# Attention on one core: the wide sums ahead of the low sums in each unit

## What was changed

In each unit the wide sums are issued ahead of the low sums. The crossed low sums now increment a semaphore of their own (`s_crossed`). An odd unit waits for the straight wide sums as before and also for the straight low sums of the unit before; an even unit waits for the crossed wide sums as before and also for the crossed low sums of the unit before.

```diff
@@
-        s_w2c, s_last = sem("s_w2c"), sem("s_last")
+        s_w2c, s_last, s_crossed = sem("s_w2c"), sem("s_last"), sem("s_crossed")
@@ low_sums
-                if not crossed:
-                    last.then_inc(s_pv, 1)
+                last.then_inc(s_crossed if crossed else s_pv, 1)
@@ the loop over units
                 if crossed and c >= 3:
-                    pe.wait_ge(s_straight, c // 2)
+                    pe.wait_ge(s_straight, min(c // 2, NC // 2))
+                    if c >= 5:
+                        pe.wait_ge(s_pv, c // 2 - 1)
                 elif c >= 4:
                     pe.wait_ge(s_ph, c // 2 - 1)
+                    pe.wait_ge(s_crossed, c // 2 - 1)
                 if c == 2:
                     pe.wait_ge(s_h, NG)
+                if 0 <= of_high < NC // 2:
+                    high_sums(of_high, crossed)
                 if of_low >= 0:
                     low_sums(of_low, crossed)
-                if 0 <= of_high < NC // 2:
-                    high_sums(of_high, crossed)
```

## The program it belongs to

```python
def _L0_attn_ref(feats):
    B, N, C = feats.shape                      # 8192 tokens of 64 numbers
    f = _l2norm(feats.reshape(B * N, C))
    scores = jnp.matmul(f, f.T) / TEMPERATURE  # 1.0
    attn = jax.nn.softmax(scores, axis=-1)
    feats_att = jnp.matmul(attn, f)
    ...
h = _L0_tok_ref(x, L0_tok_W)
h = _layernorm(h + _L0_attn_ref(h), axis=-1)
h = _layernorm(h + _L0_ffn_ref(h, ...), axis=-1)
```

## Baseline

| | before |
|---|---|
| median of 3 runs | 854.29 us (852.91 to 854.53) |
| the profiled execution | 853.86 us, span 851.8 us |
| TensorE matmul (PE) busy | 836.6 us, 98% of the span |
| VectorE (DVE) busy | 779.6 us, 92% |
| ScalarE (ACT) busy | 655.7 us, 77% |
| score matmuls (L566) | 6144, 376.1 us |
| wide sums (L583) | 4096, 275.1 us |
| low sums (L596) | 2048, 154.3 us |
| low parts on VectorE (L1088) | 512, 604.8 us |
| exponentials on ScalarE (L964) | 512, 519.6 us |

### One profiled run, no edit

One profiled execution on the slowest core, in us unless ns is written; L12 is line 12 of the kernel. 1 busy time (PEld: TensorE's weight loads), 2 busy tenths in 40 slices (PEclk: granted clock), 3 DMA queues, 4 the chain that ended last, 5 costly groups with the idle time before them and its releaser, 6 DMA issues.

```text
span 851.8 us, 33725 instructions
## 1 busy us (share of the span) xinstructions
PE 836.6 (98%) x14794; PEld 454.8 (53%) x14794; DVE 779.6 (92%) x920; ACT 655.7 (77%) x1303; POOL 182.3 (21%) x191
## 2 busy tenths in 40 slices
PE   9999999999999999999999999999999999999995
PEld 6454556655555555555555555555555555556663
DVE  3888999999999999999999998999989999999995
ACT  0278888888888888888888888788878788877874
POOL 1165910000400000000000000000000299958323
PEclk9999999999999999999999999999999999999998
DMA  9993150000000000000000000000000000000112
GB/s 288 347 219 70 27 90 3 3 2 2 3 2 3 3 2 3 2 3 3 2 3 2 2 3 3 3 2 2 3 2 3 3 2 3 3 3 4 27 28 51
DMA packets 31586, 26.22 MB, mean 31 GB/s; under 512 B 12552, under 2 KB 29456, under 8 KB 31440
## 3 DMA queue, kind: packets, MB, share of 16 engines
q1 hardware_dynamic: 22912, 15.54, 7.7%
q10 hardware_dynamic: 8464, 8.52, 3.3%
q0 software_dynamic: 64, 0.01, 0.0%
HBM read 17.77 MB, written 2.10 MB: 23 GB/s over the span
## 4 chain that ended last, share of the span: by engine, by line
PE 89%; DVE 5%; DMA 2%; issue 2%; ACT 1%; POOLq 0%; SPq 0%; DVEq 0%; POOL 0%; ACTq 0%
PE ps L566 37%; PE ps L583 26%; PE ps L596 13%; PE ps L669 3%; PE ps L768 3%; DVE ring L1088 3%; PE ps L474 2%; DMA ring<-in_x_dram 2%; PE ps L478 1%; PE ps L610 1%; PE ps L682 1%; PE ps L641 0%; DVE ring L1253 0%; PE ps L763 0%; DVE stat L1059 0%
## 5 line engine op out<-in xcount | busy, mean ns | idle before, releaser
L1088 DVE TENSOR_TENSOR ring<-ring 128x1024 f16<-128x1024 f32 x512 | 604.8, 1231 | 33.4 <-ACT ring L964 32.2
L964 ACT ACTIVATE ring<-ps 128x1024 f32<-128x1024 f32 x512 | 519.6, 1021 | 120.8 <-PE ps L566 120.5
L566 PE MATMUL ps<-big 64*64 64x512 f16 x6144 | 376.1, 375 | 1.3 <-ACT ring L964 0.9
L583 PE MATMUL ps<-ring,both_f 64*64 64x512 bf16 x4096 | 275.1, 384 | 0.0
L566 PEld LDWEIGHTS ps<-big 64*64 64x64 f16 x6144 | 176.4, 106 | 160.5 <-ACT ring L964 5.5
L583 PEld LDWEIGHTS ps<-ring,both_f 64*64 64x64 f16 x4096 | 119.2, 106 | 106.7
L596 PE MATMUL ps<-ring,both_f 64*64 64x512 f16 x2048 | 154.3, 376 | 0.1
L964 ACT ACTIVATION_READ_ACCUMULATOR ring<-ps 128x1 f32 x512 | 101.3, 198 | 0.0
L394 POOL TENSOR_SCALAR stat<-stat 128x16 f32<-128x16 f32 (+2 forms) x4 | 2.9, 723 | 444.0 <-DVE stat L1137 443.8
L596 PEld LDWEIGHTS ps<-ring,both_f 64*64 64x64 f16 x2048 | 59.8, 107 | 51.8 <-issue 2.0
L927 ACT ACTIVATE ring<-ps,b1s 128x512 f32<-128x512 f32 x64 | 40.5, 684 | 17.1 <-PE ps L669 16.9
(11 more groups left out here) (190 smaller groups left out, 545.6 us busy)
## 6 DMA issues: line engine op xcount, KB each, us to landing
ring<-in_x_dram ACTq DMA_DIRECT2D x6, 1024.0 KB, 14.8
ring<-in_x_dram SPq DMA_DIRECT2D x6, 1024.0 KB, 21.7
big<-big SPq DMA_DIRECT2D x16, 128.0 KB, 2.4
out_dram<-h SPq DMA_DIRECT2D x14, 128.0 KB, 2.4
both_f<-in_x_dram ACTq DMA_DIRECT2D x1, 1024.0 KB, 22.8
both_f<-in_x_dram SPq DMA_DIRECT2D x1, 1024.0 KB, 22.7
big<-in_x_dram SPq DMA_DIRECT2D x1, 1024.0 KB, 24.4
big<-in_x_dram ACTq DMA_DIRECT2D x1, 1024.0 KB, 14.0
```

What stands on the lines that cost most here:

```text
L566: last = mm(bank(SLOT_BANK[slot_of(s)] + r)[m:m + 64, :], of_k[r][:, 128 * k + m:128 * k + m + 64], of_q[r][:, q0 + 512 * r:q0 + 512 * r + ...
L583: last = mm(bank(sums_bank(s // NT) + half)[m:m + 64, :], fs[64 * r:64 * r + 64, s % NT, m:m + 64], probs[64 * r:64 * r + 64, s % 8, :].bi ...
L964: a(probs[:, s % 8, :], bank(SLOT_BANK[slot_of(s)], 2), ACT.Exp, accum_out=rowsum[:, s:s + 1]).then_inc(s_pr, 1)
L1088: tt(probs_lo[:, s % 8, :], probs[:, s % 8, :], probs[:, s % 8, :].bitcast(BF16)[:, 1:2 * QC:2], ALU.subtract).then_inc(s_lo, 1)
```

## Expected

The prediction took TensorE to bound the attention loop at 2.62 us a unit with no gap. Unchanged TensorE work and moved releases summed to 0 us, within about 1 us, giving 854.2 us, range 851.0 to 857.5.

## Timing with the edit

Slower: a run takes 0.69% more time than it did.

| | before | after |
|---|---|---|
| median of 5 runs | 854.29 us (852.91 to 854.89) | 859.05 us (858.73 to 862.10) |
| the profiled execution, its span | 853.86 us, 851.8 us | 858.87 us, 856.8 us |
| PE busy in 150 to 450 us | 300.0 us | 297.7 us |
| ScalarE's idle time before its squares of centred tokens | 0.9 us, 4 times | 6.3 us, 8 times |
| TensorE's idle time before scores, until an exponential ended | 6.4 us, 13 times | 16.4 us, 34 times |

The changed kernel is slower: ratio 1.0069, 95% interval 1.0056 to 1.0083. It issues the same instructions; ScalarE's and VectorE's lines have moved by two, so VectorE's low part is L1090 now and ScalarE's exponential L966.

The account below looks back on a forecast made before the run.

Parts of the forecast that it names:

- TensorE bounds the loop, and the swap costs nothing on it: Attention loop: TensorE runs 2.62 us a unit without gap; swapping the 0.43 and 0.89 us blocks leaves its work unchanged, 0 us.
- The added wait finds its count reached: TensorE, most units: the new wait asks for sums of the unit before, with 1.30 us of scores between; no wait expected.
- The wide sums release ScalarE 0.43 us earlier, which nothing waits for: End of the wide sums in each unit: their release of ScalarE comes 0.43 us earlier, and nothing waits for it.
- The first low part of every second unit starts about 0.8 us later: VectorE: straight low sums free the low buffers 0.89 us later, so this low part starts about 0.8 us later.
- VectorE still keeps the pace, and the slack of the loop is the same because the crossed low sums are later too: VectorE works 2.36 us and idles 0.27 us a unit; crossed low sums also start 0.89 us later, so slack is unchanged.
- I sum to 0 us: Whole kernel: unchanged TensorE work and moved releases add to 0 us, within about 1 us of start and tail effects.
- The strongest way to the other side, about 858 us: Slower case, about 858 us, through TensorE's added wait or the later release; chance of slower by over 0.2%: 0.24.
- One of its two ways: Early stretch and places with extra VectorE work: the later release costs 0.5 us each some eight times, about 858 us.
- Its other way, 15 ns a unit for the added wait: TensorE: the added wait holds its issue by 15 ns a unit, giving about 858 us.

## Afterwards

### Why the prediction was wrong: a second reader of VectorE's queue

The main cause of the loss is a wait of ScalarE for VectorE's side work. With the wide sums first, the straight low sums (those of the even units) end 0.9 us later in their unit. They free the buffers that VectorE's low parts write, so every fourth low part starts 0.90 us later, and what stands behind it in VectorE's queue comes later too. Once in a stretch of 1024 queries VectorE also copies out the finished sums, on the same count of straight low sums. In four of the eight stretches VectorE centres tokens between low parts, twice in each, and ScalarE squares the result between two exponentials. The last wait of VectorE ahead of the first centring of a stretch is the one at that copy (0.56 to 0.58 us, and 0.20 or 0.21 us before the change); ahead of the second it is a low part's (0.48 or 0.49 us). ScalarE's wait for the centring grew from 0.9 us to 6.3 us, in eight places; the exponentials behind it came late, and TensorE, which needs their score banks back, sat idle before scores 16.4 us instead of 6.4 us (its weight loads are counted in that, and some of it lies beside running matmuls). With ScalarE's squares issued one odd step later and nothing else altered in the changed kernel, that wait was 0 and the time 854.18 us, 1.0007 times that of the kernel before; the same edit in the kernel before gave 853.56 us, no gain. So the wait carries the loss, but for some 0.6 us at one other place, the token transposes below.

Point by point:

- **TensorE bounds the loop, and the swap costs nothing on it.** Right. The unit stayed at 2.63 us. Swapping only the crossed units, with an added wait in the even units and an added increment in the odd ones, took 854.08 us, within the interval of no change.
- **The added wait finds its count reached.** Right: the changed kernel with the squares later has every added wait and took 854.18 us (ratio at most 1.0016, 1.4 us). The Trainium skill, page "TensorE: Matmul & The Clock Gate", section "The cost: per-tile semaphore tail", has 26.3 ns for an increment at the end of a group of tiles; an estimate from that page is 128 x 26.3 ns = 3.4 us for these increments if nothing hid them. The run with only the crossed units swapped has all of them and does not show it (ratio at most 1.0012, 1.0 us).
- **The wide sums release ScalarE 0.43 us earlier, which nothing waits for.** Right as far as it was seen: swapping only the crossed units moves this release, and brought no gain (854.08 us).
- **The first low part of every second unit starts about 0.8 us later.** Right: 0.90 us.
- **VectorE still keeps the pace, and the slack of the loop is the same because the crossed low sums are later too.** Right for that loop: TensorE's idle time before the matmuls of low sums is 0.1 us before and after, with 0.6 us more at their weight loads after. The reason mattered little: with only the straight units swapped the crossed low sums are not later, and these matmuls waited 0.7 us in all.
- **"I sum to 0 us."** This is the step that failed. The sum looked at one reader of VectorE's results, the crossed low sums, whose deadline moved with the release. The centring in the same queue has another reader, ScalarE's square, whose place among the exponentials did not move. In four of the eight places it had been met with a wait of 0.24 us before, which means that no slack was left there, and the 0.90 us went in whole: 1.14 us. At the other four it had been met without a wait, and 0.43 to 0.45 us came through. The sum also left out that TensorE itself reads results of that queue: in the last stretch its token transposes wait for tokens that VectorE has normed, 0.99 us instead of 0.43 us, which costs 0.6 us.
- **The strongest way to the other side, about 858 us.** One of its two ways priced 0.5 us in some eight places with extra VectorE work; the changed kernel fell behind by 0.9 us at one and 0.24 to 0.26 us at the other of two such places in each of four stretches, so the places were right and the size was close on average. It named no chain by which they reach TensorE, and had too small a share of the chances; the range ended at 857.5 us, below the 859.05 us measured. Its other way, 15 ns a unit for the added wait, gives nearly the same time and did not happen (854.18 us with all the waits and later squares).

The Trainium skill, page "PSUM — Partial Sum Buffer", section "Engine vs sequencer instructions", says that ScalarE's queue is strictly first in, first out. The trace agrees: while ScalarE sat idle for 1.14 us until 343.36 us, the loads for the scores of the next two key blocks had run from 341.66 to 342.85 us, and no exponential went ahead of the square. In a clean unit the first exponential starts 405.66 - 404.57 = 1.09 us after the first load of its scores; by that an estimate is that it could have started here at 342.75 us, and it started at 343.90 us.

How far the changed kernel is behind grows by 4.5 us over the four stretches with squares and by 0.6 us at the token transposes. It had been 0.59 us ahead when they began, and another half microsecond came in tenths in between; together this is the 5.0 us by which the spans differ. Neither the lead nor these tenths were taken apart.

### What to carry to other kernels

When a release moves, follow the queue of the engine that it feeds: everything behind the delayed instruction moves with it, and each result there may have a reader on another engine whose place has not moved. A very short wait at such a reader (0.24 us here) is a warning that it has no slack, and an engine that is idle for a quarter of the span can still be the one that passes the delay on, if it works in order. Side work that waits for another engine can be put a step later than the earliest place: here that cost nothing (853.56 us) and took most of the loss away.

### What the runs showed of the hardware

One more satisfied wait in most units and one more increment in each second unit cost nothing that can be measured, although TensorE's blocks follow one another without a gap: with all of them, and the squares later, the ratio was 1.0007 (0.9997 to 1.0016). With only the crossed units swapped, which has half of the waits and all of the increments, it was 1.0003 (0.9993 to 1.0012).
